# Three reorderings in a fused linear-attention kernel: GpSimd's work in the first pair of a batch, the head's order, and the tail's turn and store

## Chip, cores and metric

One of the NeuronCores of a Trainium2 chip runs the whole kernel. The metric is the device time in microseconds of one execution; lower is better.

## The reference

The input X has 16 batches of 512 tokens with 128 features. Each batch is layer-normalised (xn), and two branches are computed from xn and multiplied:

```python
q, k, v = heads(Wq), heads(Wk), heads(Wv)        # 16 heads of 64
qn = max over tokens of |q|;  kn = max over tokens of |k|
q, k = q / qn, k / kn
num = cumsum(v) + einsum(q, cumsum(k v^T))
den = arange(1, n + 1) + einsum(q, cumsum(k))
s = concat(num / den) @ Wo.T + bo
g = silu((silu(xn @ Wg.T) * (xn @ Wu.T)) @ Wd.T)  # hidden size 384, weights / 127
out = X + s * g
```

## The kernel before

**Tiling.** The 16 heads are taken in pairs, so a batch has NP = 8 pairs and the kernel PAIRS = 128. The pair u = 8 b + t belongs to batch b; t runs from 0 to 7. The 512 tokens are C = 4 chunks of 128. To keep precision with 16-bit products every matrix is split into a high part (rounded to fp16) and a low part (the rest), and each product is three matmuls (`split_product`: high by high, high by low, low by high).

**One pair.** TensorE projects q and k of pair n = u + 2 (into b_q and b_k). ScalarE squares them, TensorE sums the squares over each head (b_n, line 637), VectorE takes the maximum over tokens (`reduce_norms`: norm_cols), TensorE spreads it (line 643), VectorE forms norm_prod (`norms_of_heads`), and GpSimd raises it to the power -1/2 (`invert_norms`: norm_inv). With it ScalarE writes k_hi and VectorE k_lo. For pair u TensorE forms the scores (b_s, line 668); VectorE masks them (`make_weights`, one instruction for each of the two heads), ScalarE writes w_hi, and GpSimd w_lo (`split_weights(u, h)`, line 457). TensorE then adds into b_o, in this order: sums of chunks before (line 678), the state part (line 687), and the own chunk of head 0 and head 1 (`attend_own`, line 694, 12 matmuls each, each head behind its own w_lo). VectorE divides (`normalise`: o), ScalarE writes o_hi and GpSimd o_lo, SP transposes both by DMA (oT_hi, oT_lo), and three pairs later TensorE adds the output projection into b_y (`project_out(u - 3)`). The states of pair u (line 653) need the o of pair u - 1, since they share PSUM.

**One batch.** Beside the pairs a batch has work at fixed t. At t = 0: `ln_moments` on VectorE and `ln_rstd_of` (layer norm's power, GpSimd, line 444) for batch b + 1, and `scale_gate` (gate_up, GpSimd, line 483) for batch b - 1. At t = 1: `ln_apply` (xn, VectorE, four instructions, line 1144) and the split of xn on ScalarE (`copy_rows`) and GpSimd (`rows_lo`). At t = 3 the batch before is mixed (`mix`: b_y and gate_up), turned (`turn_mixed`), and at t = 4 the residual is added (`add_residual`) and stored. The feed-forward products lie at t = 1 to 7.

**What sets the order.** Each engine has one queue, written out by hand in the functions `body(b, first, last)` of the five blocks, and waits on semaphores. So on GpSimd, at t = 0 the order is:

```python
split_weights(u, 0)
if t == 0 and not last:
    ln_rstd_of(b + 1)
if t == 0 and not first:
    scale_gate(b - 1)
split_weights(u, 1)
if u + 2 < PAIRS:
    invert_norms(u + 2)
```

after which come `rows_lo` (t = 1), `hidden_lo` (t = 2, 4, 6) and `outputs_lo(u - 1)`. On VectorE a pair begins with `normalise(u - 1)` and `split_values`, then `ln_apply` at t = 1, then `reduce_norms`, `split_q`, `split_state`, `norms_of_heads`, two `make_weights` and `split_k`. On SP it is the two transposes of pair u - 1's outputs, then the two of pair u + 2's keys.

**Head.** Before the first body, pairs 0 and 1 are prepared one by one: powers of two for scaling are worked out on small integer tiles (head_exp, head_biased, head_half, head_log, head_scale), the first x is split and projected, and the four values' products of the first half share two banks, so that each waits for v_lo of the one two before. In the first pair of batch 0 the output weights are scaled (wo_t on VectorE, wo_hi on ScalarE, wo_lo on GpSimd).

**Tail.** The last pair's o is not transposed by DMA but by TensorE (line 912) into b_q, split by ScalarE (line 1108) and VectorE (line 1446), and projected; then mixed, turned, added and stored as one block of 256 KB.

## Time and profile before

| | us |
|---|---|
| median of 3 runs | 976.52 |
| the three runs | 976.52, 973.27, 977.78 |
| profiled execution, whole | 975.64 |
| its span | 973.8 |
| granted clock of TensorE, mean over the span | 0.989 of full |

The span reaches from the first to the last instruction that the profile records; the execution's own time is 1.84 us more. Busy shares: TensorE 96%, VectorE 83%, ScalarE 75%, GpSimd 65%. In the rows PE is TensorE's matmul side, DVE is VectorE, ACT is ScalarE, POOL is GpSimd and SPq the queue of SP. A row of a timeline gives the start, the length, the engine, the line, the operation with its output and inputs, and in brackets how long the engine stood idle before it and what released it. Matmuls are pipelined: a row's length is longer than the distance to the next start.

### The profile page before, as it was taken

The page shows a single profiled execution, that of the slowest core. Times are in us where ns is not written, and L with a number is a line of the kernel's source. Part 1 is how long each engine was busy: PE and PEld are TensorE (multiplying, and loading weights), DVE is VectorE, ACT ScalarE, POOL GpSimd, SP SyncE. Part 2 cuts the span into 40 slices and gives each one's busy share as a digit, 9 for nine tenths or more (in the row PEclk, how much of TensorE's full clock was granted, in tenths as well). Part 3 has the DMA queues.
Part 4 walks back from the last instruction along what each step waited for, and adds up shares of the span by engine and source line. Part 5 has one row for each costly group of instructions (what it writes and reads, how often), then busy time and mean ns, then how long its engine had stood idle before and what let it go on. Part 6 is the DMA issues. An engine that isn't in the chain of part 4 may idle for free.

```text
span 973.8 us, 38487 instructions
## 1 busy us (share of the span) xinstructions
PE 931.0 (96%) x15063; PEld 590.4 (61%) x15063; DVE 811.2 (83%) x1949; ACT 726.9 (75%) x1348; POOL 635.0 (65%) x668
## 2 busy tenths in 40 slices
PE   4799999999999999999999999999999999999996
PEld 1356666666666666566666665666666666656663
DVE  6787988878888888888888898888888888798783
ACT  5487777777777787777877777777777778777772
POOL 6376756757666666766666676675766666676664
PEclk9899999999999999999999999999999999999998
DMA  4035353453535344443554525344343534534443
GB/s 143 18 64 84 62 110 68 86 90 71 103 66 107 67 84 94 65 109 66 86 91 72 106 59 103 74 86 91 71 101 68 111 65 78 97 69 97 68 84 64
DMA packets 288820, 80.20 MB, mean 82 GB/s; under 512 B 262016, under 2 KB 288256, under 8 KB 288640
## 3 DMA queue, kind: packets, MB, share of 16 engines
q1 hardware_dynamic: 288640, 77.73, 41.9%
q8 instruction: 121, 1.98, 0.9%
q14 instruction: 59, 0.48, 0.2%
HBM read 11.08 MB, written 4.19 MB: 16 GB/s over the span
## 4 chain that ended last, share of the span: by engine, by line
PE 63%; POOL 13%; issue 12%; DVE 8%; ACT 3%; DMA 1%; POOLq 0%; DVEq 0%; ACTq 0%
PE b_o L694 7%; PE b_s L668 7%; POOL w_lo L457 7%; PE b_o L653 6%; PE b_n L637 6%; PE b_s L584 4%; PE b_s L586 4%; PE b_s L585 4%; PE b_y L584 3%; PE b_k L584 2%; PE b_o L687 2%; PE b_k L585 2%; PE b_k L586 2%; PE b_y L586 2%; PE b_y L585 2%
## 5 line engine op out<-in xcount | busy, mean ns | idle before, releaser
L457 POOL TENSOR_TENSOR w_lo<-weights,w_hi 128x512 f16<-128x512 f32 x256 | 296.1, 1157 | 217.1 <-ACT w_hi L958 211.8
L1172 DVE SCALAR_TENSOR_TENSOR weights<-b_s,causal 128x512 f32<-128x512 f32 x256 | 164.8, 685 | 38.0 <-PE b_s L668 37.7
L945 ACT ACTIVATE k_hi<-b_k,norm_inv 128x512 f16<-128x512 f32 x127 | 87.4, 688 | 114.0 <-POOL norm_inv L450 114.0
L958 ACT ACTIVATE w_hi<-weights 128x512 f16<-128x512 f32 x256 | 160.8, 629 | 2.6 <-DVE weights L1172 1.6
L463 POOL TENSOR_TENSOR o_lo<-o,o_hi 128x512 f16<-128x512 f32 x127 | 147.3, 1160 | 1.0 <-ACT o_hi L971 1.0
L694 PE MATMUL b_o<-v_hi,w_hi 128*128 128x66 f16 x1024 | 114.7, 194 | 3.6 <-POOL w_lo L457 3.6
L450 POOL TENSOR_TENSOR norm_inv<-norm_prod,minus_half 128x1 f32<-128x1 f32 x128 | 69.2, 541 | 73.7 <-DVE norm_prod L1201 68.6
L694 PE MATMUL b_o<-v_lo,w_hi 128*128 128x66 f16 x1024 | 113.6, 193 | 0.0
L694 PE MATMUL b_o<-v_hi,w_lo 128*128 128x66 f16 x1024 | 113.0, 193 | 0.0
L951 ACT ACTIVATE v_hi<-b_s 128x512 f16<-128x512 f32 x128 | 76.3, 596 | 47.0 <-PE b_s L586 46.9
L1189 DVE TENSOR_REDUCE b_n<-b_n 128x1 f32<-128x256 f32 x128 | 55.3, 432 | 63.7 <-PE b_n L637 62.8
L653 PEld LDWEIGHTS b_o<-v_hi,k_tok 128*64 128x64 f16 x1536 | 72.8, 109 | 54.5 <-issue 53.4
L694 PEld LDWEIGHTS b_o<-v_hi,w_hi 128*128 128x128 f16 x1024 | 92.6, 97 | 15.1 <-issue 4.9
L1212 DVE SCALAR_TENSOR_TENSOR k_lo<-b_k,norm_inv,k_hi 128x512 f16<-128x512 f32 x127 | 94.4, 743 | 3.5 <-ACT k_hi L945 3.3
L694 PEld LDWEIGHTS b_o<-v_lo,w_hi 128*128 128x128 f16 x1024 | 94.2, 97 | 3.7
L668 PE MATMUL b_s<-q_hi,k_hi 64*128 64x128 f16 x1024 | 93.7, 219 | 0.7 <-DVE v_lo L1162 0.7
L694 PEld LDWEIGHTS b_o<-v_hi,w_lo 128*128 128x128 f16 x1024 | 94.3, 97 | 0.0
L1207 DVE SCALAR_TENSOR_TENSOR q_lo<-b_q,head_scale,q_hi 128x512 f16<-128x512 f32 x127 | 94.2, 742 | 0.0
L653 PE MATMUL b_o<-v_hi,k_tok 128*64 128x198 f16 (+2 forms) x1536 | 91.9, 225 | 1.3 <-issue 0.6
L668 PE MATMUL b_s<-q_lo,k_hi 64*128 64x128 f16 x1024 | 92.4, 216 | 0.0
L668 PE MATMUL b_s<-q_hi,k_lo 64*128 64x128 f16 x1024 | 92.4, 216 | 0.0
L1184 DVE TENSOR_TENSOR o<-b_o,rden 128x512 f32<-128x512 f32 x128 | 88.5, 692 | 4.4
(255 smaller groups left out, 2927.9 us busy)
## 6 DMA issues: line engine op xcount, KB each, us to landing
x_in<-X SPq DMA_DIRECT2D x16, 256.0 KB, 3.4
x_res<-X SPq DMA_DIRECT2D x16, 256.0 KB, 3.4
out<-out_sb SPq DMA_DIRECT2D x16, 256.0 KB, 2.6
k_tok<-k_hi SPq DMA_TRANSPOSE x128, 2.4
k_tok<-k_lo SPq DMA_TRANSPOSE x128, 3.0
oT_hi<-o_hi SPq DMA_TRANSPOSE x127, 3.0
oT_lo<-o_lo SPq DMA_TRANSPOSE x127, 2.4
wv<-WvT SPq DMA_DIRECT2D x1, 512.0 KB, 3.9
```

The costliest lines, as they stand in the source:

```text
L457: pool.tensor_tensor(w_lo[:, h], weights[:, h], w_hi[:, h], ALU.subtract).then_inc(w_lo_ready[h], 1)
L463: pool.tensor_tensor(o_lo[:, u % 2], o[:, u % 2], o_hi[:, u % 2], ALU.subtract)\
L584: pe.matmul(out_ps, s_hi, m_hi, start=start, stop=False, skip_group_check=True)
L653: mm = pe.matmul(st_ps[h * DH:(h + 1) * DH, j:3], k_tok[:, u % 2, k_part, j, h * DH:(h + 1) * DH], moving.to_broadcast([P, 3 - j, VE]), st ...
L668: mm = pe.matmul(b_s_both[:, h, cols], k_part[rows, u % 2, cols], q_part[rows, u % 3, cols], start=(p == 0), stop=(p == 2), skip_group_che ...
L694: mm = pe.matmul(o_bank(h)[:, c], w_part[:, h, c], v_part[:, half, c, 2 * pair + h, :], start=False, stop=(c == C - 1 and p == 2), skip_gr ...
L945: act.activation(k_hi[:, n % 2], k_bank(n), ACT.Copy, scale=norm_inv[:, 0:1]).then_inc(k_hi_ready, 1)
L958: act.activation(w_hi[:, h], weights[:, h], ACT.Copy).then_inc(w_hi_ready[h], 1)
L1172: dve.scalar_tensor_tensor(out=weights[:, h], in0=b_s_both[:, h].rearrange("p (c q) -> p c q", c=C), scalar=W_SCALE, in1=causal_all, op0=A ...
L1184: dve.tensor_tensor(o[:, u % 2].rearrange("p c h e -> p h c e"), o_banks[:, :, :, 0:DH], rden[:, :, :, :].to_broadcast([P, 2, C, DH]), ALU ...
L1207: dve.scalar_tensor_tensor(out=q_lo[:, n % 3], in0=q_bank(n), scalar=head_col[:, n % NP:n % NP + 1], in1=q_hi[:, n % 3], op0=ALU.mult, op1 ...
L1212: dve.scalar_tensor_tensor(out=k_lo[:, n % 2], in0=k_bank(n), scalar=norm_inv[:, 0:1], in1=k_hi[:, n % 2], op0=ALU.mult, op1=ALU.subtract) ...
```

## The change

On **GpSimd**, `split_weights(u, 1)` and `invert_norms(u + 2)` go ahead of `ln_rstd_of` and `scale_gate`; the last pair's `split_weights(u, 1)` leaves GpSimd for VectorE; wo_lo moves from the first to the second pair of batch 0. On **ScalarE**, wo_hi moves likewise, and in the head `square_k(1)` goes before `scale_q(0)`. On **VectorE** the head's order changes, and in the first pair of batch 0 `split_k` goes ahead of the work on the output weights. In the **tail** TensorE turns the last pair's o before `project_out(PAIRS - 2)`, and the last batch is mixed, turned (into two banks), added and stored in two halves.

```diff
--- before.py
+++ after.py
@@ -201,6 +201,8 @@
         b_v = b_s_both[:, 0]
         b_f = b_s_both[:, 1]
         first_banks = (b_s_both[:, 0], b_s_both[:, 1], b_s_both[:, 0], b_s_both[:, 1])
+
+        last_banks = (b_n, b_k)
 
         def sums_bank(b):
             return b_n if b else b_y
@@ -419,8 +421,11 @@
                     if u + 2 < PAIRS:
                         turn_keys(u + 2)
             batches(body)
-            store(NB - 1)
-            sp.wait_ge(out_stored, 16 * NB)
+            for half in range(2):
+                sp.wait_ge(out_ready, NB + half)
+                sp.dma_start(out_dram[NB - 1][:, 2 * half:2 * half + 2, :], out_sb[:, 2 * half:2 * half + 2, :])\
+                    .then_inc(out_stored, 16)
+            sp.wait_ge(out_stored, 16 * (NB + 1))
 
         @block.gpsimd
         def _(pool):
@@ -554,20 +559,21 @@
                 for t in range(NP):
                     u = b * NP + t
                     split_weights(u, 0)
+                    if u + 1 < PAIRS:
+                        split_weights(u, 1)
+                    if u + 2 < PAIRS:
+                        invert_norms(u + 2)
                     if t == 0 and not last:
                         ln_rstd_of(b + 1)
                     if t == 0 and not first:
                         scale_gate(b - 1)
-                    split_weights(u, 1)
-                    if u + 2 < PAIRS:
-                        invert_norms(u + 2)
                     if t == 1 and not last:
                         rows_lo(b + 1)
                     if t in (2, 4, 6):
                         hidden_lo(b, t // 2 - 1)
                     if not (first and t == 0):
                         outputs_lo(u - 1)
-                    if first and t == 0:
+                    if first and t == 1:
                         pool.wait_ge(wo_hi_ready, 1)
                         pool.tensor_tensor(wo_p[1][:, :, :], wo_t[:, :, :], wo_p[0][:, :, :],
                                            ALU.subtract).then_inc(wo_lo_ready, 1)
@@ -906,14 +912,19 @@
 
             batches(body)
             project_out(PAIRS - 3)
-            project_out(PAIRS - 2)
             pe.wait_ge(o_ready, PAIRS)
             for c in range(C):
                 mm = pe.transpose(b_q[:, c * P:(c + 1) * P], o[:, (PAIRS - 1) % 2, c].rearrange("p h e -> p (h e)"),
                                   ident[:, :])
             mm.then_inc(oT_ps_last, 1)
+            project_out(PAIRS - 2)
             project_out(PAIRS - 1)
-            turn_mixed(NB - 1)
+            for half in range(2):
+                pe.wait_ge(mixed_ready, NB + half)
+                for i in range(2):
+                    c = 2 * half + i
+                    mm = pe.transpose(last_banks[half][:, i * P:(i + 1) * P], mixed[:, c * P:(c + 1) * P], ident[:, :])
+                mm.then_inc(final_ps, 1)
 
         head_col = head_scale[:, :].bitcast(F32)
 
@@ -1037,8 +1048,8 @@
                 act.wait_ge(ffn_scaled, i + 1)
                 act.activation(part, w, ACT.Copy).then_inc(ffn_hi_ready, 1)
             square_q(1)
+            square_k(1)
             scale_q(0)
-            square_k(1)
             act.wait_ge(ffn_scaled, 3)
             act.activation(wd_p[0][:, :, :], wd[:, :, :], ACT.Copy).then_inc(ffn_hi_ready, 1)
             act.wait_ge(wv_scaled, 2)
@@ -1090,13 +1101,13 @@
                     copy_state(u)
                     if not (first and t == 0):
                         copy_outputs(u - 1)
+                    if first and t == 1:
+                        act.wait_ge(wo_t_ready, 1)
+                        act.activation(wo_p[0][:, :, :], wo_t[:, :, :], ACT.Copy).then_inc(wo_hi_ready, 1)
                     if t == 1 and not last:
                         copy_rows(b + 1)
                     if t in (2, 4, 6):
                         hidden_hi(b, t // 2 - 1)
-                    if first and t == 0:
-                        act.wait_ge(wo_t_ready, 1)
-                        act.activation(wo_p[0][:, :, :], wo_t[:, :, :], ACT.Copy).then_inc(wo_hi_ready, 1)
                     if more:
                         scale_k(n)
                     if u + 1 < PAIRS:
@@ -1172,6 +1183,11 @@
                 dve.scalar_tensor_tensor(out=weights[:, h], in0=b_s_both[:, h].rearrange("p (c q) -> p c q", c=C),
                                          scalar=W_SCALE, in1=causal_all, op0=ALU.add, op1=ALU.mult)\
                     .then_inc(weights_ready, 1)
+
+            def split_last_weights(u):
+                dve.wait_ge(w_hi_ready[1], u + 1)
+                dve.wait_ge(o_ps, 2 * u)
+                dve.tensor_tensor(w_lo[:, 1], weights[:, 1], w_hi[:, 1], ALU.subtract).then_inc(w_lo_ready[1], 1)
 
             o_banks = b_o_both[:, :, 0:C * VE].rearrange("p h (c e) -> p h c e", c=C)
 
@@ -1330,6 +1346,7 @@
             dve.tensor_scalar(head_half[:, :], head_biased[:, :], 1, None, ALU.logical_shift_right)\
                 .then_inc(head_step, 1)
             dve.wait_ge(head_step, 4)
+            reduce_norms(0)
             dve.scalar_tensor_tensor(out=head_log[:, :], in0=qk_half[:, 0:1].to_broadcast([P, NP]),
                                      scalar=127.0 + Q_LOG - QK_LOG - X_LOG, in1=head_half[:, :],
                                      op0=ALU.add, op1=ALU.subtract).then_inc(head_step, 1)
@@ -1339,20 +1356,19 @@
             dve.wait_ge(head_scale_ready, 1)
             dve.tensor_tensor(head_scale_sq[:, :], head_col, head_col, ALU.mult).then_inc(head_step, 1)
             dve.wait_ge(head_step, 6)
-            ln_statistics(1)
-            reduce_norms(0)
+            norms_of_heads(0)
             split_q(0)
-            norms_of_heads(0)
             reduce_norms(1)
-            split_q(1)
-            norms_of_heads(1)
             split_k(0)
             dve.wait_ge(v_filled, 2)
             split_values(0, 0, 1, first_banks[0])
+            norms_of_heads(1)
+            split_q(1)
             split_xc(0)
             split_values(0, 1, 2, first_banks[1])
             split_k(1)
             split_values(0, 2, 3, first_banks[2])
+            ln_statistics(1)
             split_values(0, 3, 4, first_banks[3])
             split_sums(0, 0)
 
@@ -1425,28 +1441,42 @@
                         split_q(n)
                     if first and t == 0:
                         split_sums(0, 1)
+                    if u == PAIRS - 1:
+                        split_last_weights(u)
                     split_state(u)
                     if more:
                         norms_of_heads(n)
                     if u + 1 < PAIRS:
                         make_weights(u + 1, 0)
                         make_weights(u + 1, 1)
+                    if more:
+                        split_k(n)
                     if first and t == 0:
                         dve.wait_ge(wo_scaled, 1)
                         dve.tensor_tensor(wo_t[:, :, :], wo_s[:, :, :],
                                           col_down[:, :].bitcast(F32).rearrange("p (o d) -> p o d", o=1)
                                           .to_broadcast([P, NP, D]), ALU.mult).then_inc(wo_t_ready, 1)
                         scale_output()
-                    if more:
-                        split_k(n)
 
             batches(body)
             normalise(PAIRS - 1)
             dve.wait_ge(oT_hi_last, 1)
             dve.tensor_tensor(oT_lo[:, (PAIRS - 1) % 3], b_q[:, :].rearrange("p (c q) -> p c q", c=C),
                               oT_hi[:, (PAIRS - 1) % 3], ALU.subtract).then_inc(oT_lo_last, 1)
-            mix(NB - 1)
-            add_residual(NB - 1)
+            dve.wait_ge(y_part, PAIRS)
+            dve.wait_ge(gate_up_ready, NB)
+            for half in range(2):
+                cols = slice(half * N // 2, (half + 1) * N // 2)
+                dve.scalar_tensor_tensor(out=mixed[:, cols], in0=b_y[:, cols], scalar=bo_t[:, :], in1=gate_up[:, cols],
+                                         op0=ALU.add, op1=ALU.mult).then_inc(mixed_ready, 1)
+            dve.wait_ge(res_loaded, 16 * NB)
+            dve.wait_ge(out_stored, 16 * (NB - 1))
+            for half in range(2):
+                dve.wait_ge(final_ps, NB + half)
+                dve.tensor_tensor(out_sb[:, 2 * half:2 * half + 2, :].rearrange("p c d -> p (c d)"),
+                                  last_banks[half][:, 0:N // 2],
+                                  x_res[:, 2 * half:2 * half + 2, :].rearrange("p c d -> p (c d)"), ALU.add)\
+                    .then_inc(out_ready, 1)
 
 
 def kernel(L0_attn_X, L0_attn_Wq, L0_attn_Wk, L0_attn_Wv, L0_attn_Wo, L0_attn_bo,
```

## Rows read from the trace of the kernel before

**Rows 1.** The page, busy time of each engine.
```profile
PE 931.0 (96%) x15063; PEld 590.4 (61%) x15063; DVE 811.2 (83%) x1949; ACT 726.9 (75%) x1348; POOL 635.0 (65%) x668
```

**Rows 2.** What TensorE waited for: us in total, times, longest us.
```profile
PE b_o L694 <- POOL w_lo L457: 3.6, 14, 0.3
```

**Rows 3.** Timeline of GpSimd, batch 7, first pair: start us, us, operation.
```profile
450.13 1.01 POOL L444 TENSOR_TENSOR ln_rstd<-ln_var,minus_half 128x4 f32<-128x4 f32 x1 [1.40 <-DVE ln_var L1134]
451.11 1.04 POOL L483 TENSOR_TENSOR gate_up<-gate,out_up 128x512 f32<-128x512 f32 x1
452.11 1.16 POOL L457 TENSOR_TENSOR w_lo<-weights,w_hi 128x512 f16<-128x512 f32 x1
453.86 1.16 POOL L463 TENSOR_TENSOR o_lo<-o,o_hi 128x512 f16<-128x512 f32 x1
```

**Rows 4.** Timeline of ScalarE, batch 7: w_hi of head 1, pairs 0 and 1.
```profile
450.18 0.63 ACT L958 ACTIVATE w_hi<-weights 128x512 f16<-128x512 f32 x1
...
457.38 0.63 ACT L958 ACTIVATE w_hi<-weights 128x512 f16<-128x512 f32 x1
```

**Rows 5.** Timeline of TensorE, batch 7, head change of pair 0 to pair 1.
```profile
452.96 0.20 PE L694 MATMUL b_o<-v_hi,w_lo 128*128 128x66 f16 x1
...
453.41 0.19 PE L694 MATMUL b_o<-v_hi,w_hi 128*128 128x66 f16 x1 [0.26 <-POOL w_lo L457]
453.44 0.19 PE L694 MATMUL b_o<-v_lo,w_hi 128*128 128x66 f16 x1
...
453.94 0.39 PE L584 MATMUL b_s<-wv_hi,x_hi 128*128 128x512 f16 x1
...
455.46 0.39 PE L584 MATMUL b_k<-x_hi,wk_hi 128*128 128x512 f16 x1
...
458.84 0.28 PE L643 MATMUL b_n<-norm_cols,head_rows 128*128 128x4 f32 x2
```

**Rows 6.** Timeline of VectorE, batch 7, pair 0 to pair 1.
```profile
452.13 1.15 DVE L1201 SCALAR_TENSOR_TENSOR norm_prod<-norm_sq,head_scale_sq 128x1 f32<-128x1 f32 x1
...
456.76 1.11 DVE L1144 TENSOR_SCALAR xn<-x_in,ln_mean,ln_rstd 128x128 f32<-128x128 f32 x4
457.78 0.43 DVE L1189 TENSOR_REDUCE b_n<-b_n 128x1 f32<-128x256 f32 x1
```

**Rows 7.** Instructions of norm_prod: ns min/median/max, first and last start.
```profile
L1201 DVE SCALAR_TENSOR_TENSOR norm_prod<-norm_sq,head_scale_sq x128: 219/220/1156, 24.9 to 948.5; 128x1 f32<-128x1 f32 x128
```

**Rows 8.** Timeline of the head, VectorE beside GpSimd.
```profile
20.18 0.92 POOL L541 TENSOR_TENSOR wg_lo<-wg,wg_hi 128x384 f16<-128x384 f32 x1
...
20.33 0.79 DVE L1328 TENSOR_SCALAR head_biased<-head_exp 128x8 int32<-128x8 int32 x1
...
21.05 0.91 POOL L541 TENSOR_TENSOR wu_lo<-wu,wu_hi 128x384 f16<-128x384 f32 x1
...
21.16 0.84 DVE L1330 TENSOR_SCALAR head_half<-head_biased 128x8 int32<-128x8 int32 x1
```

**Rows 9.** Timeline of GpSimd, head: the power of pair 1.
```profile
30.50 0.54 POOL L450 TENSOR_TENSOR norm_inv<-norm_prod,minus_half 128x1 f32<-128x1 f32 x1 [3.62 <-DVE k_lo L1212]
```

**Rows 10.** Timeline of TensorE: key product of pair 3.
```profile
49.82 0.39 PE L584 MATMUL b_k<-x_hi,wk_hi 128*128 128x512 f16 x1 [2.35 <-DVE k_lo L1212]
```

**Rows 11.** Timeline of TensorE, tail.
```profile
964.24 0.38 PE L584 MATMUL b_y<-oT_hi,wo_hi 128*128 128x512 f16 x1 [2.58 <-DMA oT_lo<-o_lo]
...
964.89 0.60 PE L912 MATMUL b_q<-ident,o 128*128 128x128 f32 x4
...
966.99 0.58 PE L584 MATMUL b_y<-oT_hi,wo_hi 128*128 128x512 f16 x1 [1.50 <-DVE oT_lo L1446]
```

**Rows 12.** Timeline of VectorE, tail.
```profile
961.27 0.69 DVE L1184 TENSOR_TENSOR o<-b_o,rden 128x512 f32<-128x512 f32 x1
...
968.47 0.75 DVE L1225 SCALAR_TENSOR_TENSOR mixed<-b_y,bo_t,gate_up 128x512 f32<-128x512 f32 x1 [1.62 <-PE b_y L586]
```

**Rows 13.** Timeline of SP's queue: the last store.
```profile
971.14 0.39 SPq L355 DMA_DIRECT2D out<-out_sb  x1
```

## The prediction

> **What bounds the kernel now.** I read the page first: TensorE is busy for 96% of the span [rows 1]. So time can be won only where TensorE stands still, and that is what I looked for next, in the list of what TensorE waited for. Apart from the head and the tail, one line there recurs: b_o on GpSimd's w_lo, 14 times [rows 2]. These are the first pairs of batches 1 to 14, the batches in which GpSimd has both ln_rstd and gate_up to do between the two heads' w_lo. The timeline of one of them (batch 7) shows why: w_hi of head 1 is finished at 450.81, but GpSimd turns to ln_rstd at 450.13 and gate_up at 451.11, and reaches w_lo only at 452.11 [rows 3, 4].
>
> The price on TensorE is more than the 0.26 us in the list. Starts that are 0.03 us apart within b_o (453.41 to 453.44) are 0.45 us apart at the head change (452.96 to 453.41): 0.42 lost. Eleven steps of 0.03 later, at 453.74, starts the last b_o; the values' product comes at 453.94, 0.17 late. Six products lie between it and the key product, 0.217 us each (three take 0.65 from 964.24 to 964.89), so that is due at 455.25 and comes at 455.46: 0.21 lost [rows 5, 11]. The last two come from the same delay: VectorE's norm_prod takes 1.15 us here, against a median of 0.22, and ends with w_lo [rows 3, 6, 7], so the next weights, norm_inv and k_hi are all late. Together 0.80 us a batch, 11.2 us in 14 batches.
>
> **The change, part 1: GpSimd in later batches.** Nothing is added, six operations of t = 0 are permuted. New order: w_lo of head 1 starts when w_hi is there, about 450.9, and ends at 452.0; norm_prod (start 452.13) finds GpSimd idle, takes 0.22, and norm_inv starts at 452.43, 0.93 earlier than now. Weights start when the scores end, about 452.3 instead of 453.20; k_lo follows. All three waits above are then gone. What moves back: ln_rstd to 452.9 to 453.9, gate_up to 453.9 to 454.9, o_lo to 454.9 to 456.1 (now 453.86), and w_lo of the next pair to 456.0 to 457.2, each by its own duration [rows 3]. Who waits for these? The layer norm's xn needs ln_rstd, 2 us later; the product with gate_up is made three pairs on; the transposing DMA of o_lo goes out 1.1 us later on SP, with the key transposes of pair 2 queued behind it, which TensorE needs a pair and a half later. I cost those at nothing, covered by pair 1; were the cover gone, the whole 1.1 us would show on TensorE.
>
> The unknown is xn. It now runs at 456.76 for 1.11 us (four operations) while GpSimd is idle, and reduce_norms follows at 457.78 [rows 6]. VectorE will come there some 0.9 us earlier, at 455.8, in the middle of o_lo, with w_lo of pair 1 directly behind. Rows of the head show that such operations block one another: head_biased stood from 20.33 to 21.12, until wg_lo ended at 21.10, and head_half from 21.16 to 22.00, until wu_lo ended at 21.96; wu_lo itself started at 21.05 [rows 8]. So a waiting VectorE operation does get its turn between two of GpSimd's, but the next one may lose it again. If the four xn stay together, they end near 457.0, reduce_norms starts at 456.9, and TensorE, which wants its result at 458.04 (458.84 less 0.80, [rows 5]), sees nothing. Bounds of part 1: -11.2 us, and the rivals' +17.8 us. I take -11.2: four operations in a row with 0.26 us between starts leave less room than the gap before head_half, which waited for its forerunner's result.
>
> The Trainium skill, "SBUF — State Buffer", section "Who interferes with whom", says that VectorE in a 2-port mode and GpSimd exclude each other for a whole instruction, and that issue order decides who blocks. By that rule taken literally, with each xn asking anew, w_lo comes in between, and the sum would be the slower rival's; the trace agrees as to the blocking and does not show a run of VectorE operations against a waiting GpSimd.
>
> **Part 2: the head.** Three things. (a) VectorE takes reduce_norms(0) before head_log, moves ln_statistics(1) (0.87 us, four operations) behind the third v_lo, and puts k_lo(0) and v_lo(0) ahead of the second pair's norms. The power of pair 0 gains nothing: it stands behind wd_lo on GpSimd, whose w_hi half on ScalarE is not earlier. The power of pair 1, now at 30.50 after waiting for VectorE's k_lo(0) [rows 9], gains about 2.2: k_lo(0) no longer stands behind a wait for the norms of pair 1. Behind it the shorter queue for v_lo adds up to 0.7, less what ln_statistics now takes there. I take 2.5, bounds 1 and 3. (b) In pair 0, k_lo(2) goes ahead of wo_t and scale_output, and ScalarE's wo_hi moves to t = 1. TensorE's one wait of 2.35 us at 49.82 [rows 10] goes, but not its value: normalise(0) stays behind wo_t on VectorE and TensorE's states(1) needs it. wo_t, which like norm_prod reads two tensors from SBUF, may also be held by w_lo of pair 1. I take 0.5, bounds 0 and 2.3. (c) wo_lo, on GpSimd for some 2 us, now stands in pair 1 before w_lo of pair 2: 0.3 lost, bounds 0 and 1.5. Also TensorE may find its clock lower after a quieter head; this is in the lower bounds. Head: -2.7, from 0 to -5.3.
>
> **Part 3: the tail.** Now project_out of pair 126 waits 2.58 us for the DMA of oT_lo and starts at 964.24; the last pair's turn starts behind it at 964.89, and its own project_out at 966.99, 2.10 later [rows 11]. The last o is ready at 961.96 [rows 12]. Turned first, it takes the same 2.10 and is ready at 964.1, inside the wait. So project_out of pair 127 follows pair 126 at 964.89 instead of 966.99: -2.10, and it runs at a 512-column product of 0.38 rather than 0.58 and more if the clock holds [rows 11]: 0.6 more. From mixed (968.47) to the store's issue (971.14) are 2.67 us in three full steps [rows 12, 13]. In halves, half the first and half the last step lie beside others: 0.37 and 0.34 less, plus something of TensorE's, against two more starts of about 0.1: -0.6. The landing of the second half is not later than that of a whole; I take 0. split_last_weights on VectorE (0.75 us at most by mixed, an operation of the same size [rows 12], even if it waits for one w_lo) lies in an idle stretch before state_lo and is worth nothing. Tail: -3.3, bounds -2.1 and -4.
>
> The Trainium skill, same page, section "The DMA setup-cost knee", advises one large transfer over several. No row shows two halves; a second fixed cost of about 2 us, in series, would make the tail -1.3.
>
> **Sum.** -11.2 - 2.7 - 3.3 = -17.2 us. The profiled execution took 975.64 us (span 973.80 and 1.84 around it): 958.4. It lies 0.9 below the median of 976.52, which is within the three runs' spread; I leave it at 958.4. What a measurement of this kernel can tell from no change is about 0.5%, 4.9 us.
>
> **Rivals.**
> (1) w_lo gets in once among the xn, after the first or second: xn ends about 457.8 and reduce_norms starts where it does today. TensorE's product on norm_cols, now 458.84, could be no earlier than about 458.47, and restarts with 0.1 lost: 0.28 kept of 0.80, -3.9 in all. With head and tail -6.0: 965.7. For it: rows 8. Chance 0.20.
> (2) w_lo of both heads get in, the second late, with one xn left: reduce_norms at about 458.5, 0.45 us a batch lost: +6.3 - 6.0: 975.9. Chance 0.14.
> (3) The slower side: both w_lo get in, each after one xn. w_hi of head 1 of pair 1 is made at 457.38 to 458.01 [rows 4], 0.8 earlier in the new order, so ready at 457.2, just as the first w_lo ends; GpSimd then has no pause. xn ends near 459.1, reduce_norms moves from 457.78 to 459.0, and b_o of pair 1 with it: 1.27 a batch, +17.8 - 6.0: 987.4. It decides where each xn must ask again and a waiting GpSimd is served. Chance 0.20.
> (4) The change does not do what it says: t = 0 finds another last wait (norm_cols, then the state) and keeps its length. Only -6.0: 969.6. Chance 0.04.
> My forecast has the remaining 0.42.
>
> **How the numbers follow.** Faster by over 0.5% (below 971.6): forecast, (1), (4): 0.66. Same: (2), 0.14. Slower: 0.20. The range leaves out (3) alone; below it takes in the bounds of head and tail (-3.3 together: 955.1), above it reaches (2) with 2 us for its own: 955 to 978. The fast cases by themselves would be 955 to 970.
>
> **What would show it.** In the profile after, the line b_o on w_lo must be gone from TensorE's waits, norm_prod must be 0.22 everywhere, and the period of batch 7 must be shorter by 0.8. xn decides: four in 1.1 to 1.3 us, or one of 0.7 and more with b_n on norm_cols new among TensorE's waits. In the tail, the transposes of o stand at 962, in the wait for oT_lo; in the head, the power of pair 1 near 28.3. I am wrong if a batch is longer than before.

## The result and the profile after

The changed kernel takes 978.61 us (median of 10 runs, 978.03 to 980.62) against 975.51 us for the kernel before (10 runs, 972.75 to 977.78): ratio 1.0039, 95% interval 1.0026 to 1.0052. It is slower by 2.5 to 5.1 us, where 958.4 us had been forecast, within 955 to 978. The profiled execution has a span of 976.4 us, against 973.8 before.

The page's busy row stands against [rows 1]: TensorE's busy time is 6.5 us shorter, VectorE's is 15.8 us longer, with three instructions more. An operation that stands blocked counts as busy.

```profile
PE 924.5 (95%) x15063; PEld 587.9 (60%) x15063; DVE 827.0 (85%) x1952; ACT 730.8 (75%) x1348; POOL 634.6 (65%) x667
```

The list of TensorE's waits (us in total, times, longest us) shows what replaced [rows 2]. The line on w_lo is gone, as forecast, and a costlier one, b_n on norm_cols, stands at the top; the kernel before has it with 2 waits, 3.0 us, all in the head.

```profile
PE b_n L649 <- DVE norm_cols L1207: 19.6, 17, 1.4
```

Batch 7 shows the cause. First GpSimd's timeline (start us, us, operation; in brackets the idle time before it), against [rows 3]: the order is the one written, and norm_prod, whose instruction rows now read 219/220/221 ns against [rows 7], no longer holds the power.

```profile
452.79 1.16 POOL L462 TENSOR_TENSOR w_lo<-weights,w_hi 128x512 f16<-128x512 f32 x1 [2.15 <-ACT w_hi L969]
454.34 0.55 POOL L455 TENSOR_TENSOR norm_inv<-norm_prod,minus_half 128x1 f32<-128x1 f32 x1 [0.39 <-DVE norm_prod L1217]
454.85 1.02 POOL L449 TENSOR_TENSOR ln_rstd<-ln_var,minus_half 128x4 f32<-128x4 f32 x1
455.83 1.04 POOL L488 TENSOR_TENSOR gate_up<-gate,out_up 128x512 f32<-128x512 f32 x1
456.83 1.16 POOL L468 TENSOR_TENSOR o_lo<-o,o_hi 128x512 f16<-128x512 f32 x1
457.95 2.38 POOL L462 TENSOR_TENSOR w_lo<-weights,w_hi 128x512 f16<-128x512 f32 x2
...
459.17 1.16 POOL L462 TENSOR_TENSOR w_lo<-weights,w_hi 128x512 f16<-128x512 f32 x1
```

The row before the last holds both w_lo of pair 1; asked from 459.2 on, the second stands by itself, the last row. Then VectorE's timeline of the same stretch, against [rows 6]:

```profile
454.04 0.22 DVE L1217 SCALAR_TENSOR_TENSOR norm_prod<-norm_sq,head_scale_sq 128x1 f32<-128x1 f32 x1
...
457.75 2.92 DVE L1155 TENSOR_SCALAR xn<-x_in,ln_mean,ln_rstd 128x128 f32<-128x128 f32 x4
460.59 0.42 DVE L1205 TENSOR_REDUCE b_n<-b_n 128x1 f32<-128x256 f32 x1
461.04 0.16 DVE L1207 TENSOR_TENSOR norm_cols<-b_n,norm_pick 128x4 f32<-128x4 f32 x1
```

Four xn take 2.92 us, not 1.11, and w_lo of both heads of pair 1 (457.95 to 459.11, 459.17 to 460.33) lie inside them. The same view of narrower windows takes the row of the xn apart (an xn that nothing holds lasts 0.34 us): the first alone; the first two; the second and third; the last two.

```profile
457.75 0.34 DVE L1155 TENSOR_SCALAR xn<-x_in,ln_mean,ln_rstd 128x128 f32<-128x128 f32 x1
...
457.75 1.45 DVE L1155 TENSOR_SCALAR xn<-x_in,ln_mean,ln_rstd 128x128 f32<-128x128 f32 x2
...
458.00 2.41 DVE L1155 TENSOR_SCALAR xn<-x_in,ln_mean,ln_rstd 128x128 f32<-128x128 f32 x2
...
459.11 1.55 DVE L1155 TENSOR_SCALAR xn<-x_in,ln_mean,ln_rstd 128x128 f32<-128x128 f32 x2
```

The first xn ends at 458.09. The second, issued at 458.00, ends at 459.20, 0.09 after the first w_lo. The third, issued at 459.11, ends at 460.41, 0.08 after the second w_lo. The fourth ends at 460.66. So after each operation of GpSimd exactly one xn passes before the next w_lo takes its turn, and the last two run together because GpSimd has nothing ready. TensorE meets it here, in its timeline:

```profile
461.26 0.39 PE L649 MATMUL b_n<-norm_cols,head_rows 128*128 128x4 f32 x2 [1.17 <-DVE norm_cols L1207]
```

Without that row's 1.17 us of idle time the batch would be shorter than before; with it, b_o of the same pair comes every 58.50 us from batch to batch, against 57.89 before: 0.61 more, 8.5 us in 14 batches. (1.17 us in 14 batches, and three waits in the head, are the 19.6 us of the list.) By the starts of b_o (here and below, the first product of a pair's own chunk, [rows 5]) the whole difference of the two spans divides thus:

| stretch | before | after | difference |
|---|---|---|---|
| start to b_o of pair 8 | 105.28 | 102.96 | -2.3 |
| to b_o of pair 127 | 854.82 | 863.45 | +8.6 |
| to the end | 13.70 | 9.99 | -3.7 |

The tail's timeline of VectorE, against [rows 12]:

```profile
962.86 0.79 DVE L1190 TENSOR_TENSOR w_lo<-weights,w_hi 128x512 f16<-128x512 f32 x1
...
967.58 0.69 DVE L1200 TENSOR_TENSOR o<-b_o,rden 128x512 f32<-128x512 f32 x1
...
972.12 0.88 DVE L1470 SCALAR_TENSOR_TENSOR mixed<-b_y,bo_t,gate_up 128x256 f32<-128x256 f32 x2 [1.77 <-PE b_y L592]
973.23 0.42 DVE L1476 TENSOR_TENSOR out_sb<-b_n,x_res 128x256 f32<-128x256 f32 x1 [0.24 <-PE b_n L926]
```

TensorE's timeline of the tail, against [rows 11]:

```profile
968.33 0.66 PE L917 MATMUL b_q<-ident,o 128*128 128x128 f32 x4 [0.38 <-DVE o L1200]
970.62 0.38 PE L590 MATMUL b_y<-oT_hi,wo_hi 128*128 128x512 f16 x1 [1.64 <-DMA oT_lo<-o_lo]
...
971.27 0.38 PE L590 MATMUL b_y<-oT_hi,wo_hi 128*128 128x512 f16 x1
...
972.66 0.44 PE L926 MATMUL b_n<-ident,mixed 128*128 128x128 f32 x2 [0.58 <-DVE mixed L1470]
```

SP's queue, against [rows 13]:

```profile
973.68 0.90 SPq L426 DMA_DIRECT2D out<-out_sb  x2
```

The turn (968.33) now lies in the wait for oT_lo's DMA (970.62), and project_out of the last pair follows 0.65 us behind that of the pair before, at 0.38 us a product. From the first store's issue to the end are 2.7 us, as before (971.14 to 973.8), although the second half is issued 0.44 us behind the first. In the head, by GpSimd's timeline, the power of pair 1 comes at 28.04 instead of [rows 9], 2.46 us earlier (how much of it is the new order's, the head's experiments tell), and the wait of [rows 10] is gone:

```profile
28.04 0.55 POOL L455 TENSOR_TENSOR norm_inv<-norm_prod,minus_half 128x1 f32<-128x1 f32 x1 [1.39 <-DVE norm_prod L1217]
```

### The profile page after: what moved, and what is told of

Read it like the earlier page. It is cut to its first block, busy times and chain, and to the rows that moved or that the text cites. A ratio compares the mean times of both kernels' runs of the same rounds, so it can differ in the third digit from the quotient of the medians.

```text
span 976.4 us, 38490 instructions
## 1 busy us (share of the span) xinstructions
PE 924.5 (95%) x15063; PEld 587.9 (60%) x15063; DVE 827.0 (85%) x1952; ACT 730.8 (75%) x1348; POOL 634.6 (65%) x667
## 4 chain that ended last, share of the span: by engine, by line
PE 57%; DVE 14%; issue 14%; POOL 13%; ACT 1%; DMA 1%; POOLq 0%; DVEq 0%
PE b_o L700 7%; PE b_s L674 7%; POOL w_lo L462 7%; PE b_o L659 4%; PE b_n L643 4%; DVE xn L1155 4%; PE b_s L590 4%; PE b_s L592 4%; PE b_s L591 4%; PE b_o L693 2%; PE b_y L590 2%; POOL o_lo L468 2%; POOL hid_lo L473 2%; PE b_k L590 2%; PE b_k L592 2%
```

## The experiments

Two theories stood at first. By the one, the batches' loss is the alternation of xn and w_lo, which GpSimd's new order brings into each other's way. By the other, ln_rstd and what hangs on it simply come too late, whatever w_lo does. In the expectations the first is A and the second C, where they are named by letters; B there puts the loss into the head or the tail, and the first two experiments exclude it. All kernels' intervals are ratios to the kernel before on the same chip (974.4 to 975.5 us).

**GpSimd's order alone.**

```diff
                     split_weights(u, 0)
+                    split_weights(u, 1)
+                    if u + 2 < PAIRS:
+                        invert_norms(u + 2)
                     if t == 0 and not last:
                         ln_rstd_of(b + 1)
                     if t == 0 and not first:
                         scale_gate(b - 1)
-                    split_weights(u, 1)
-                    if u + 2 < PAIRS:
-                        invert_norms(u + 2)
```

> Edit: the kernel before with the permutation on GpSimd at t = 0 alone. Theory A (each xn must ask anew for what it shares with GpSimd, and a waiting w_lo is served between two of them): the whole loss is here, 14 batches of +0.61 us = +8.6 against before, near 984.1; four xn of a batch take 2.9 us instead of 1.1. Theory B (the loss comes from the head or the tail, and the batches' length differs for some other reason): no change to before, near 975.5.

Measured: 985.67 us, ratio 1.0104 (1.0086 to 1.0121), +8.4 to +11.8 us. The batch has the length of the changed kernel's, 58.5 us, and its timeline shows the same pattern (VectorE, then GpSimd):

```profile
459.40 2.92 DVE L1144 TENSOR_SCALAR xn<-x_in,ln_mean,ln_rstd 128x128 f32<-128x128 f32 x4
462.25 0.42 DVE L1189 TENSOR_REDUCE b_n<-b_n 128x1 f32<-128x256 f32 x1
```

```profile
459.61 2.38 POOL L457 TENSOR_TENSOR w_lo<-weights,w_hi 128x512 f16<-128x512 f32 x2
```

The loss is all this part's. In the profiles the batches hold 8.7 us of it (863.53 us from b_o of pair 8 to that of pair 127, against 854.82). The tail is 1.1 us longer as well, although its code is the old one; TensorE's mean granted clock over it was 0.63, against 0.70.

**Everything but GpSimd's order in the batches.**

```diff
                     split_weights(u, 0)
-                    if u + 1 < PAIRS:
-                        split_weights(u, 1)
-                    if u + 2 < PAIRS:
-                        invert_norms(u + 2)
...
+                    if u + 1 < PAIRS:
+                        split_weights(u, 1)
+                    if u + 2 < PAIRS:
+                        invert_norms(u + 2)
```

> Edit: the changed kernel with GpSimd's old order at t = 0; head and tail stay changed. Theory A: batches as long as before (57.9 us, w_lo waits back), head -2.3 and tail -3.7 against before: near 969.5. Theory B: near 978.6, as the changed kernel.

Measured: 969.31 us, ratio 0.9936 (0.9921 to 0.9950). Head and tail together save 4.9 to 7.7 us, and the wait of [rows 2] is back as it was:

```profile
PE b_o L700 <- POOL w_lo L462: 3.6, 14, 0.3
```

**The changed kernel with gate_up at the end of t = 1.** The order of power and w_lo stays; only one operation of 1.04 us leaves the row in front of pair 1's w_lo, while ln_rstd stays late.

```diff
-                    if t == 0 and not first:
-                        scale_gate(b - 1)
...
+                    if t == 1 and not first:
+                        scale_gate(b - 1)
```

> Edit: the changed kernel with gate_up moved from t = 0 to the end of t = 1 on GpSimd; ln_rstd stays behind the norms' power. Theory A: w_lo of pair 1 comes 1.0 us earlier, xn meets only its end and runs through before the second w_lo; the 0.80 us a batch that the prediction counted are won in full: 969.5 - 11.2 = 958.3, xn 1.1 to 1.5 us. Rival C (xn is late because the power ln_rstd is late, not because of the w_lo): ln_rstd stays where it is, so xn and the time stay: near 978.6.

Measured: 959.63 us, ratio 0.9829 (0.9810 to 0.9848). Its batch is 57.06 us long, 1.44 less than the changed kernel's and 0.83 less than the one before. VectorE's timeline of batch 7, then GpSimd's:

```profile
450.23 1.21 DVE L1155 TENSOR_SCALAR xn<-x_in,ln_mean,ln_rstd 128x128 f32<-128x128 f32 x4
451.36 0.42 DVE L1205 TENSOR_REDUCE b_n<-b_n 128x1 f32<-128x256 f32 x1
```

```profile
449.43 1.16 POOL L462 TENSOR_TENSOR w_lo<-weights,w_hi 128x512 f16<-128x512 f32 x1
451.65 1.16 POOL L462 TENSOR_TENSOR w_lo<-weights,w_hi 128x512 f16<-128x512 f32 x1 [1.06 <-ACT w_hi L969]
```

The first w_lo starts 0.80 us ahead of the xn and ends at 450.59, so it holds the first xn only; the second waits for its w_hi until 451.65, when the xn have been through for 0.2 us. The theory of the late ln_rstd falls: ln_rstd is where the changed kernel has it, and no batch waits. (The next run takes ln_rstd forward, which this theory would also reward, so it is this one that decides.)

**The changed kernel with ln_rstd back ahead of head 1's w_lo.** Another way to take one operation out of the same row, now with gate_up in it.

```diff
+                    if t == 0 and not last:
+                        ln_rstd_of(b + 1)
                     if u + 1 < PAIRS:
                         split_weights(u, 1)
...
-                    if t == 0 and not last:
-                        ln_rstd_of(b + 1)
```

> Edit: the changed kernel with ln_rstd put back ahead of w_lo of head 1, gate_up still behind the norms' power. Theory A: w_lo of head 1 ends at about 452.3 on batch 7's old clock, before TensorE wants it at 453.0; w_lo of pair 1 ends 1 us earlier than in the changed kernel, so xn meets one w_lo only: near 958.5, like the run with gate_up late. Rival C: also faster, since the power is early: near 958 to 970. Were one collision already enough for the loss: near 970 or above.

Measured: 959.42 us, ratio 0.9834 (0.9814 to 0.9854); four xn in 1.23 us, period 57.06. The first w_lo of pair 1 again starts 0.79 us ahead of the xn. Either operation may stay in the row; both are too many.

**Both of these moves together.** Diff: the two above.

> The kernel after with both repairs: ln_rstd ahead of w_lo of head 1 and gate_up at the end of t = 1. Each of them alone already brings the four xn back to 1.2 us and leaves no wait on norm_cols or w_lo in the batches, so if nothing else is waited for the two together give 959.5 as each one did. If the later rstd still cost TensorE something in the one and the early one delays w_lo in the other, both show under 959, at most 0.2 us a batch less (956.7). Slower, near 962, if ln_rstd in front of w_lo makes norm_prod wait again in this order.

Measured: 958.14 us, ratio 0.9829 (0.9811 to 0.9848), four xn in 1.10 us with no w_lo near them. It has the lowest median, but its interval is that of the other two: what the second move adds cannot be told from nothing.

**The tail, piece by piece.** The turn first alone:

```diff
-            project_out(PAIRS - 2)
             pe.wait_ge(o_ready, PAIRS)
...
             mm.then_inc(oT_ps_last, 1)
+            project_out(PAIRS - 2)
```

> Edit: the kernel before, with the last pair's o turned ahead of the project_out of the pair before it, nothing else. The prediction's step: -2.1 for the wait and -0.6 if the clock holds, so -2.7: near 972.8, and the products into b_y of pair 127 directly behind those of pair 126, 0.38 us each. Rival: TensorE's clock falls in the quieter tail and half of the 0.6 and more is lost: -2.1.

Measured: 972.34 us, ratio 0.9977 (0.9965 to 0.9988), 1.2 to 3.4 us saved. In its profile TensorE's clock falls within the tail (0.73 on average), so that the last pair's products take 0.39, 0.60 and 0.63 us; in the changed kernel, with 0.95, all take 0.38. The halves alone (the diff's SP, TensorE and VectorE parts with last_banks):

```diff
-            turn_mixed(NB - 1)
+            for half in range(2):
...
-            mix(NB - 1)
-            add_residual(NB - 1)
+            for half in range(2):
```

> Edit: the kernel before, with the last batch mixed, turned, added and stored in two halves, nothing else. The prediction's step: -0.6, near 974.9. Measured in the changed kernel head, tail and batches leave about -0.9 to -1.0 for it. Rival: a second store costs a fixed time in series: near +1.4.

Measured: 975.20 us, ratio 1.0003 (0.9990 to 1.0016): not told from nothing. Its forecast of 0.6 less lies inside the interval, and so does a loss of 1.4. (Its profile has a tail of 12.8 us; the five profiles with the whole old tail have 13.7 to 14.9.) The whole tail on the kernel before (both pieces, and the last pair's second w_lo on VectorE):

```diff
+                        if u + 1 < PAIRS:
+                            split_weights(u, 1)
-                        split_weights(u, 1)
...
+                    if u == PAIRS - 1:
+                        split_last_weights(u)
```

> The kernel before with the whole tail (last pair turned first, last batch ended in halves, the last pair's second w_lo on VectorE). Sum of the single parts: turn first 2.2 us, halves -0.3, so 973. By the traces' tails (first b_o of the last pair to the end: 13.7 us before, 10.0 after): 4 us less, 971. The profile decides which piece makes the difference: with halves alone the tail was 12.8, with the turn alone 11.7; if they add up, 10.8.

Measured: 971.10 us, ratio 0.9966 (0.9955 to 0.9977), 2.2 to 4.4 us saved, near 3.3. Its tail is 10.9 us long in the profile, where the expectation had 10.8 if the pieces add up. The timed gain excludes the tail of 1.3 that the prediction estimated from a second fixed cost of 2 us in series (the Trainium skill, "SBUF — State Buffer", section "The DMA setup-cost knee"). In the changed kernel's trace each half lands 1.9 us after its issue, and the second is issued 0.44 us behind the first: the landings lie beside each other.

**The head, piece by piece.** VectorE's order and square_k alone:

```diff
+            reduce_norms(0)
...
-            ln_statistics(1)
-            reduce_norms(0)
+            norms_of_heads(0)
             split_q(0)
-            norms_of_heads(0)
...
+            ln_statistics(1)
```

> Edit: the kernel before, with VectorE's order before the first pair as changed (and square_k(1) ahead of scale_q(0)), nothing else. The prediction's step (a): -2.5; the trace of the changed kernel has the first b_o of pair 0 2.4 us earlier: near 973.1. Rival: the gain is lost again in the first pairs (normalise behind the output weights), 975.5.

Measured: 974.75 us, ratio 1.0000 (0.9990 to 1.0010). The work on the output weights later, alone:

```diff
-                    if first and t == 0:
+                    if first and t == 1:
                         pool.wait_ge(wo_hi_ready, 1)
...
+                    if more:
+                        split_k(n)
...
-                    if more:
-                        split_k(n)
```

> Edit: the kernel before, with the work on the output weights of pair 0 behind split_k on VectorE, and wo_hi and wo_lo in the second pair, nothing else. The prediction's steps (b) and (c): -0.5 and +0.3. The changed kernel's trace says +0.3 and +0.3 (b_o of pairs 1 and 3 against pair 0): near 976.1. Rival: it is worth its whole wait, -2.3: 973.2.

Measured: 974.65 us, ratio 0.9998 (0.9987 to 1.0010). The whole head on the kernel before (both diffs together):

> The kernel before with all three pieces of the head together (VectorE's and ScalarE's order, k_lo of the third pair ahead of the output weights, the weights' ScalarE half in pair 1). Additive theory: the two pieces timed singly gave -0.1 and -0.2 us at intervals of 1 us, so all three together give about 974.7, beside 975 for the kernel before. Interaction theory: head and tail together gave -6.1 us and the tail's trace is 4 us shorter, so 2 us must be the head's and appear only when its pieces stand together: 973. In the trace the additive theory has the first b_o of batch 4 (pair 8) near 104.5 us from the start, as in the kernels with the old head (103.1 to 105.3), the interaction theory near 103.0 and always below the one of the kernel before in the same call.

Measured: 974.03 us, ratio 0.9991 (0.9979 to 1.0002), 2.0 us saved to 0.2 lost. And the other way round, the kernel of 959.63 us with the old head (its edit in excerpt, VectorE and GpSimd):

```diff
-            reduce_norms(0)
...
+            ln_statistics(1)
+            reduce_norms(0)
+            split_q(0)
             norms_of_heads(0)
-            split_q(0)
...
-                    if first and t == 1:
+                    if first and t == 0:
```

> The kernel after with gate_up at the end of t = 1 (which ran in 959.6 us) and the head as in the kernel before. If the change of the head is worth 1 to 2 us, 961; if it is worth nothing, as its single pieces say, 959.6. The batches keep their period of 57.06 us and the tail its 10.2 us in either case, so that the whole difference must stand before the first b_o of pair 8.

Measured: 959.30 us, ratio 0.9847 (0.9829 to 0.9865), against 0.9829 with the new head: 1.8 us, and each ratio is uncertain by that much. (The two ran on different chips, so their ratios are compared and not their medians.) The expectation that the batch and the tail stay as they were holds (from b_o of pair 8 to that of pair 127 843.49 us against 843.62, tail 9.92 against 10.25); that the difference stands before pair 8 doesn't show: there this profile is 0.5 us ahead of the other (103.69 against 104.23).

The profiles tell why so little arrives. Over the seven profiles of kernels with the old order of VectorE in the head, the first b_o comes on average at 44.71 us, over the seven with the new one at 43.08: 1.6 earlier. At b_o of pair 8, the first of batch 1, it is 104.40 against 103.71: 0.7 is left. Even of the 1.6 a part is the clock's and not the order's. Where the mean granted clock between 20 and 45 us was 0.93, the first b_o came at 44.03 and 44.18 in the old heads and at 42.67 to 42.90 in the new; where it was 0.86, at 44.25 and at 43.18 and 43.20. So the order by itself is worth 1.1 to 1.3 us there. One part of that is given back in a new wait. TensorE's timeline of the whole head on the kernel before:

```profile
49.62 0.28 PE L653 MATMUL b_o<-v_hi,k_tok 128*64 128x198 f16 x2 [1.43 <-DVE o L1184]
...
51.78 0.41 PE L643 MATMUL b_n<-norm_cols,head_rows 128*128 128x4 f32 x2 [1.45 <-DVE norm_cols L1191]
```

The wait of [rows 10] (2.35 us) is gone, and 1.43 and 1.45 us on o and norm_cols have come for it, because wo_t still stands in front of both on VectorE:

```profile
45.77 2.13 DVE L1438 TENSOR_TENSOR wo_t<-wo_s,col_down 128x1024 f32<-128x1024 f32 x1
...
48.88 0.69 DVE L1184 TENSOR_TENSOR o<-b_o,rden 128x512 f32<-128x512 f32 x1
...
51.11 0.42 DVE L1189 TENSOR_REDUCE b_n<-b_n 128x1 f32<-128x256 f32 x1
```

And wo_t itself has grown. It takes 2.13 us in all seven profiles in which it stands behind split_k, and 1.22 in the seven in which it does not: it now meets GpSimd's w_lo of pair 1 (45.66 to 46.81 in this profile), and is held as the xn are in the batches. So 0.91 us of the delay is the main experiment's collision once more. With VectorE's order alone the two waits are absent, the 2.34 us on k_lo stay, and pair 8 comes at 103.08. The other part is the clock. The stretches view (length, TensorE busy, granted clock, DMA share, GB/s) of the kernel before, and of the 959.30 us kernel, which has the same head:

```profile
20.00:45.00 25.00, 17.22 (x154) 0.80 0.08 17
45.00:55.00 10.00, 7.65 (x119) 0.83 0.11 22
```

```profile
20.00:45.00 25.00, 15.58 (x189) 0.93 0.08 17
45.00:55.00 10.00, 7.66 (x116) 0.83 0.15 31
```

TensorE's mean granted clock between 20 and 45 us was 0.80 of 2.4 GHz in the one and 0.93 in the other: programs that don't differ up to there stood at the lower level, 1.2 GHz, for different lengths of time. It goes on behind the first b_o. From it to b_o of pair 8 the mean granted clock was 1.00 in two of the profiles, 0.97 in eight and 0.94 in four, and the stretch took 58.8 and 59.1 us, 59.5 to 60.2, and 61.1 to 61.6. Among those at 0.97 the old heads take 59.7 on average and the new ones 60.1, so that at like clocks 0.4 us is given back. Three of the four at 0.94 have new heads; whether the new order brings the clock down there isn't shown. Pair 8 came between 103.06 and 106.14 us in the seven old heads. A head's gain of 1 or 2 us lies within that spread.

## Why the prediction was wrong

**Part 1's removed waits: right, to 0.4 us.** Forecast 0.80 us a batch and 11.2 in all. The kernel with gate_up late has all three gone and a batch 0.83 shorter than before, 11.6 us in 14; its stretch from pair 8 to pair 127 is 11.2 shorter (843.62 against 854.82).

**Part 1's xn: the step that failed.** "If the four xn stay together, they end near 457.0"; I took that case because the 0.26 us between their starts leave less room than the gap in [rows 8], and gave it 0.42. The times at which the operations would meet were right: on the old kernel's clock (1.91 us less) the xn start at 455.84, o_lo at 454.92 and the first w_lo at 456.04, against 455.8, 454.9 and 456.0. What happens where they meet was not: the four took 2.92 us, TensorE stood still for 1.17, and a batch grew by 0.61 where 0.80 less was forecast, the prediction's own sign of being wrong. The runs show that room is not what counts. Each xn waits anew, and a GpSimd operation that stands waiting is served between any two. The prediction's rival (3) said so and was given 0.20; what [rows 8] show, one operation each in turn, was already this rule, and I argued it away with a distance. The Trainium skill, "SBUF — State Buffer", section "Who interferes with whom", says that VectorE's 2-port modes and GpSimd lock each other out for a whole instruction; taken literally, as the prediction itself notes, it gives that case, and the trace agrees: behind each w_lo of 1.16 us one xn ends, 0.09 and 0.08 us after it.

**Rival (3)'s mechanism, mis-sized.** It priced the alternation at 1.27 us a batch (987.4 us in all); the batch grew by 0.61. Two terms were off. Measured from b_o of pair 0, the xn begin 0.92 us earlier, as foreseen (0.96), but they last 2.84 us up to reduce_norms, not 3.2: reduce_norms comes 0.90 late and not 1.22. An xn between two w_lo is nearly hidden, since it ends 0.09 after the first of them; so each w_lo adds 0.90 to the 1.11 of the four, and not its 1.16. And b_n on norm_cols had room: in the kernel before, the reduction starts at 457.78 and norm_cols is ready some 0.6 later, 0.4 before TensorE starts on it at 458.84 [rows 5, 6]. Of 0.90, 0.39 went into this room and 0.51 showed (TensorE's product on norm_cols starts that much later, measured from b_o of pair 0); 0.10 came for the restart. The right price needed a look at when TensorE is ready, not only at how late VectorE is.

**Part 2, the head: too high.** (a) was 2.5 us. The power of pair 1 does move by 2.46, and the first b_o by 2.43 in the two profiles, but that this meets the forecast is luck: the kernel before ran that stretch at a granted clock of 0.80 and the changed one at 0.93. At like clocks the order is worth 1.1 to 1.3 us at the first b_o and some 0.4 less at pair 8. Timed, the whole head is worth 0.9 (between 2.0 and -0.2), or 1.8 by the pair of kernels at 959 us. (b), 0.5 us: nothing, since wo_t stays in front of o and reduce_norms, and is held 0.91 us by w_lo of pair 1, as the prediction had feared; the text saw it in front of the states, and not that the reduction is behind it as well. (c), 0.3 us lost, can't be told from zero: (b) and (c) together were timed at a ratio of 0.9998. What the head is worth within 0 to 3 us stays open: head and tail together gave 6.2 us, the two alone 4.2, with intervals of 1.4 and 1.6. In the profiles 0.9 of that difference stands in the tail, 10.0 us long at a mean clock of 1.00 where head and tail are changed together, and 10.9 at 0.74 where the tail is changed alone.

**Part 3, the tail: right.** Forecast 3.3, bounds 2.1 and 4; timed 3.3 (2.2 to 4.4), and 3.7 in the trace. The turn was forecast at 2.7, of which 2.10 for the wait and 0.6 if the clock holds; alone it was timed at 2.2 (1.2 to 3.4), and in that run the clock did not hold to the end. The halves' 0.6 cannot be told from zero.

**Sum.** The two experiments that share the change between them give +10.1 for GpSimd's order and -6.2 for head and tail, +3.9 us together, and 3.8 us is what the ratio 1.0039 says. By the terms it is +8.6 in the batches, -3.3 in the tail and -0.9 to -1.8 in the head: +3.5 to +4.4.

## What to carry to other kernels

- Where VectorE has a run of operations that GpSimd's can hold up, as they did these xn, the run is not a unit. Count how many GpSimd operations can be waiting while it lasts, and add each of them (here 0.9 us for one of 1.16); then ask how far the engine behind it has room. Removing a wait by permuting GpSimd's queue shifts every later operation of the queue, and the shifted ones must be laid beside VectorE's rows, not only beside their consumers.
- Where two such queues just collide, moving one operation out of the crowded stretch can be enough: here either of the two that were tried, each of about 1 us, turned +0.4% into -1.7%.
- In an ending, turn the last piece before waiting for a transfer: here that was worth about the whole step that stood behind the wait (2.10 us in the rows, 1.2 to 3.4 timed).
- Before crediting an order with time in single profiles, compare the granted clock of the stretch: here about half of the head's 2.4 us was the clock's.

## What the runs showed of the hardware beyond that

GpSimd's operations can be the ones that are held. In the changed kernel the last pair's second w_lo is on VectorE (962.86, 0.79 us, above), and GpSimd's w_lo of the same pair, right behind its o_lo, takes 1.61 us where every other takes 1.16:

```profile
961.93 1.16 POOL L468 TENSOR_TENSOR o_lo<-o,o_hi 128x512 f16<-128x512 f32 x1
963.06 1.61 POOL L462 TENSOR_TENSOR w_lo<-weights,w_hi 128x512 f16<-128x512 f32 x1
```

VectorE's operation is issued within o_lo (until 963.09) and ends at 963.65; the w_lo that follows o_lo takes 0.45 us more than the others. The same pair of lengths, 0.79 to 0.81 and 1.61 to 1.63, stands in all seven profiles with this edit, and no other w_lo in them is as long. Both engines' operations were thus served in turn here too. That each waits for the other's end is read from these times and was not tried by itself.
